# The feed-forward weights are loaded in five portions during the prologue instead of in one after its convolutions

## The edit

Of the twelve pieces, pieces 0 and 1 are now issued when the convolutions of the first round are done (pro_conv1 at 2), 2 and 3 after the second round, 4 and 5 after the third, 6 and 7 after the fourth, and only the four down pieces 8 to 11 after the fifth, where all twelve were issued before. The issues stand between the halo copies and edge fills of GpSimd's program. The function load_weights is unchanged (L1080), and so are all waits for the weights.

```diff
--- before.py
+++ after.py
@@ -1124,6 +1124,10 @@
                                 var2, rstd2, shift2)
 
             steps = {"norm1": norm1, "norm1q": norm1q, "xbeta": xbeta, "norm2": norm2, "normq": normq}
+            hold(pool, pro_conv1, 2)
+            load_weights(0, 2)
+            hold(pool, pro_conv1, 4)
+            load_weights(2, 2)
 
             hold(pool, pro_band, 36)
             hold(pool, pro_out2, 2)
@@ -1134,11 +1138,15 @@
                                     ).then_inc(pro_halo, 1)
             hold(pool, pro_conv2, 2)
             nc.gpsimd.memset(l1_odd[:, :, LW - 1:LW], 0.0).then_inc(pro_edge, 1)
+            hold(pool, pro_conv1, 6)
+            load_weights(4, 2)
             hold(pool, pro_band, 54)
             hold(pool, pro_conv2, 3)
             nc.gpsimd.memset(l1[:, :, 0:1], 0.0).then_inc(pro_edge, 1)
+            hold(pool, pro_conv1, 8)
+            load_weights(6, 2)
             hold(pool, pro_conv1, 10)
-            load_weights(0, PIECES)
+            load_weights(8, 4)
             pool.wait_ge(ld_const, 96)
             for t in range(DSUB):
                 xbeta(0, 0, t)
```

## The computation

```python
x = L0_attn_x                                  # (2, 4096, 512) f32
def mixer(x):                                  # wavelet levels around linear attention
    low, highs = x, []
    for _ in range(2):
        l = dwconv(low, h_filter)[:, ::2]; h = dwconv(low, g_filter)[:, ::2]
        highs.append(h); low = l
    low = linear_attention(low, 16)            # q = k = elu(h) + 1, v = h
    for h in reversed(highs):
        up_l = repeat(low, 2, axis=1); up_h = repeat(h, 2, axis=1)
        low = dwconv(up_l, h_synth) + dwconv(up_h, g_synth)
    return layer_norm(x + low, norm_gamma, norm_beta)
def ffn(x):                                    # weights are int32, scaled by 1/127
    gate = einsum('bsd,hd->bsh', x, w_gate / 127)      # w_gate, w_up (1536, 512)
    up   = einsum('bsd,hd->bsh', x, w_up / 127)
    return einsum('bsh,dh->bsd', silu(gate) * up, w_down / 127)   # w_down (512, 1536)
x = layernorm(x + mixer(x))
x = layernorm(x + ffn(x))
```

## The kernel as it stood

| | |
|---|---|
| median of 3 executions | 1289.84 us (1288.71 to 1292.55) |
| the profiled execution | 1288.71 us, span 1286.9 us |
| TensorE busy | 1238.5 us (96%) |
| VectorE busy | 981.1 us (76%) |
| ScalarE busy | 688.6 us (54%) |
| GpSimd busy | 365.6 us (28%) |
| DMA packets in GpSimd's queue (q0) | 4.72 MB written, 2.1% of the 16 engines' span |
| DMA packets in SyncE's queue (q1) | 81.81 MB, 19.7% of the 16 engines' span |

### Profiler output for the unedited kernel

One profiled execution on the slowest core, in us unless ns is written; L12 is line 12 of the kernel. 1 busy time (PEld: TensorE's weight loads), 2 busy tenths in 40 slices (PEclk: granted clock), 3 DMA queues, 4 the chain that ended last, 5 costly groups with the idle time before them and its releaser, 6 DMA issues.

```text
span 1286.9 us, 19447 instructions
## 1 busy us (share of the span) xinstructions
PE 1238.5 (96%) x6000; PEld 637.3 (50%) x6000; DVE 981.1 (76%) x1921; ACT 688.6 (54%) x1427; POOL 365.6 (28%) x794
## 2 busy tenths in 40 slices
PE   8998899989999999989999999999999999999998
PEld 6876444445444444445444444444444444444443
DVE  7988799959999599975998479946997499935231
ACT  6854653467445763467544663466445663466332
POOL 0025314144132431243241431233132424043101
PEclk9999899999999999999999999999999999999999
DMA  7694610017000320015000220013000400010000
GB/s 244 209 218 93 194 37 33 2 58 222 16 33 24 128 78 25 9 40 175 18 33 9 102 88 26 9 50 131 16 33 24 155 17 33 0 64 2 25 9 33
DMA packets 47269, 87.36 MB, mean 68 GB/s; under 512 B 8400, under 2 KB 24016, under 8 KB 46304
## 3 DMA queue, kind: packets, MB, share of 16 engines
q1 hardware_dynamic: 45472, 81.81, 19.7%
q0 software_dynamic: 1728, 4.72, 2.1%
HBM read 66.04 MB, written 25.19 MB: 71 GB/s over the span
## 4 chain that ended last, share of the span: by engine, by line
PE 38%; issue 20%; DVE 14%; ACT 8%; POOL 8%; DVEq 0%; POOLq 0%; ACTq 0%
PE ps_up L575 6%; PE ps_up L576 6%; PE ps_gate L575 6%; PE ps_gate L576 6%; PE ps_down L593 5%; PE ps_down L594 5%; DVE low L1187 3%; DVE hid L1542 3%; POOL rs L1118 3%; DVE h_f L1555 2%; DVE s_chan L1187 2%; ACT junk L1030 1%; ACT junk_r L845 1%; PE ps_y L559 1%; POOL rs L1115 1%
## 5 line engine op out<-in xcount | busy, mean ns | idle before, releaser
L575 PE MATMUL ps_gate<-x_hi,w 128*128 128x512 f16 x768 | 292.1, 380 | 3.1 <-DVE x_lo L1350 2.4
L575 PE MATMUL ps_up<-x_hi,w 128*128 128x512 f16 x768 | 291.4, 379 | 0.8 <-DVE h_f L1555 0.5
L576 PE MATMUL ps_gate<-x_lo,w 128*128 128x512 f16 x768 | 292.1, 380 | 0.0
L593 PE MATMUL ps_down<-w,hid 128*128 128x512 f16 x768 | 291.9, 380 | 0.0
L594 PE MATMUL ps_down<-w,hid 128*128 128x512 f16 x768 | 291.7, 380 | 0.0
L576 PE MATMUL ps_up<-x_lo,w 128*128 128x512 f16 x768 | 291.3, 379 | 0.0
L1555 DVE SCALAR_TENSOR_TENSOR h_f<-ps_up,h_f 128x512 f32<-128x512 f32 x192 | 130.8, 684 | 148.0 <-ACT h_f L1048 90.0
L1048 ACT ACTIVATE h_f<-ps_gate 128x512 f32<-128x512 f32 x192 | 111.7, 586 | 90.3 <-PE ps_gate L576 90.2
L1040 ACT ACTIVATE hid<-h_f 128x512 f16<-128x512 f32 x192 | 119.8, 624 | 72.2 <-DVE h_f L1555 71.7
L1542 DVE TENSOR_TENSOR hid<-h_f,hid 128x512 f16<-128x512 f32 x192 | 143.5, 748 | 3.3 <-ACT hid L1040 1.5
L575 PEld LDWEIGHTS ps_up<-x_hi,w 128*128 128x128 f16 x768 | 75.3, 98 | 93.6 <-DVE h_f L1555 3.4
(11 more groups left out here) (249 smaller groups left out, 1891.6 us busy)
## 6 DMA issues: line engine op xcount, KB each, us to landing
xt<-x_tok SPq DMA_DIRECT2D x64, 256.0 KB, 2.7
out<-z SPq DMA_DIRECT2D x64, 256.0 KB, 2.0
xa<-x_chan SPq DMA_DIRECT2D x28, 515.0 KB, 5.5
xb<-x_chan SPq DMA_DIRECT2D x7, 2060.0 KB, 8.3
w<-weights POOLq DMA_DIRECT2D x12, 384.0 KB, 11.8
q_in<-q_scratch SPq DMA_DIRECT2D x7, 518.0 KB, 8.2
h_in<-h_scratch SPq DMA_DIRECT2D x7, 518.0 KB, 9.2
h_scratch<-h SPq DMA_DIRECT2D x7, 512.0 KB, 10.9
```

The lines of the kernel that those rows point to most:

```text
L575: pe.matmul(ps_gu[k % 2][g][:, :], w, x1_hi[:, b, c, :], start=(c == 0), stop=False)
L576: mm = pe.matmul(ps_gu[k % 2][g][:, :], w, x1_lo[:, b, c, :], start=False, stop=(c == NC - 1))
L593: pe.matmul(ps_d[t % 2][:, :], h_hi[:, k, t * P:(t + 1) * P], w, start=(k == 0), stop=False)
```

## A guess before measuring

TensorE was taken to bound the prologue and almost everything behind it. With 0 us gained and 0 to 4 us lost to DMA contention, about 1 us likeliest, the forecast was 1290.8 us, range 1286.0 to 1296.5.

## Measured

Change in run time: +0.56%.

The changed kernel takes 1298.41 us (median of 5, 1297.37 to 1299.98) against 1291.92 us for the kernel before (median of 5, 1288.71 to 1292.77). The ratio, worked out over the executions and not from the two medians, is 1.0056, 95% interval 1.0040 to 1.0074. The two profiled executions lie further apart than the medians, 1299.54 and 1288.71 us, so sizes read from their traces are those of this pair.

What follows compares the result with a forecast made beforehand.

Steps and rivals of the forecast that it cites:

- Nothing gained: Prologue, 70 to 106 us: an earlier copy frees GpSimd and the DMA engines, but nothing on the path waited; 0 us gain.
- The rival that a lighter load between 70 and 106 us would speed up the close: Heavy DMA traffic slows VectorE or the prologue's closing; without it some 5 us go, to 1285 us; chance 0.15 faster.
- One reading of the profile: Around the change's end, TensorE's one long wait, before the first gate product, is on VectorE's x_lo.
- Where the loss arises: Prologue rounds: early pairs fall beside loads of the next x block and stores of keys, whose landing ScalarE awaits.
- How much reaches TensorE: Prologue: about half the delay reaches TensorE; 0 to 4 us lost, about 1 us in the likeliest case.
- The failed step: Prologue rounds: ScalarE and VectorE have some idle time, so about half of the delay was taken as reaching TensorE.
- The gap of 5.75 us: Prologue: between the keys' store issued at 55.94 us and ScalarE taking the buffer at 61.69 us.
- A price for each pair: Prologue: a pair at about 55 us can delay the keys' store 1 to 4 us; that at 41 us likewise.

## Review

### Why the prediction was wrong on the size, and what the time went into

**The main cause.** The prologue reuses one tile for the keys in every round, and ScalarE may overwrite it only when its store has landed. The early weight pieces share the DMA engines with these stores. In the changed kernel the three stores took 9.5, 8.3 and 13.9 us, against 7.6, 5.6 and 7.7 us in the kernel before, and all lay on the chain that set the end. With a second tile for the keys, which takes away this wait and leaves the transfers as they are (the stores still took 9.1, 9.7 and 10.2 us), the changed kernel took 1290.54 us against 1291.19 us for the kernel before, a ratio of 0.9995 (0.9984 to 1.0005), where with one tile the ratio was 1.0056. The same tile on the kernel before changed nothing (0.9998). With the early issues kept but copying only 16 columns each the kernel took 1290.7 us, so it is the bytes and not GpSimd's work.

**Nothing gained: right.** The prediction counted 0 us for freeing GpSimd and the DMA engines after the convolutions. GpSimd began its beta additions 6 us earlier and then waited 23.15 us for ScalarE. The rival that a lighter load between 70 and 106 us would speed up the close, to 1285 us, got no support; that time lay below the prediction's own range, which began at 1286.0 us. One reading of the profile was incomplete: beside the wait of 2.4 us ahead of the first gate product TensorE had one of 3.0 us for ScalarE in the close. It was 1.9 us after the change, and no part of the argument hangs on it.

**Where the loss arises: right.** The prediction named the pairs at about 41 and 55 us beside the keys' stores, and the loads of x. The changed kernel has ScalarE waiting 7.5 us in all on those stores (1.4 us before) and TensorE 1.3 us on a load of x. The wait on x is there with two key tiles too, where nothing was lost.

**How much reaches TensorE: wrong.** The prediction gave 0 to 4 us in all, with about half hidden in idle time of ScalarE and VectorE, and 1 us in the likeliest case. The medians moved 6.5 us (1291.92 to 1298.41); another 2.1 us of the miss are the base, as the prediction started from 1289.84 us. The failed step is the idle time. The profile of before showed gaps on both engines, but they are gaps within a closed loop: the store lands, ScalarE makes the next keys, VectorE sums them, and SyncE issues the next store. The gap of 5.75 us that the prediction saw between the store issued at 55.94 us and ScalarE's next write of the tile was the store itself, which took 5.6 us. In the changed kernel the part outside the store took 58.09 - (40.76 + 9.48) = 7.85 us. A round of TensorE took 14.45 us in the kernel before (its convolutions start at 33.08 and 47.53 us), so a store may take 14.45 - 7.85 = 6.6 us before the loop sets the pace. In the kernel before, the store that held ScalarE was issued at 40.44 us and landed in 7.6 us. The next went out 15.50 us later, and the one after that 13.46 us later: on average 14.48 us, no slack left. So what the pairs add to the stores is passed on whole: the first two stores together took 4.5 us longer after the change, and with 0.3 us that the first was already late, this is the 4.80 us by which the fourth round's store slipped (74.20 against 69.40 us). The second tile works because it gives each store two rounds.

**The last round: left out.** The prediction priced the pairs of the rounds and not the last portion. In the kernel before the last store was issued at 69.40 us, 0.64 us ahead of the weights. In the changed kernel the store had slipped to 74.20 us and the issue of the four down pieces only to 72.06 us, and the store landed in 13.9 us instead of 7.7 us. ScalarE waited 3.67 us for it. These are the landmarks in the three traces:

| us from the start | before | changed | changed, two key tiles |
|---|---|---|---|
| store of the fourth round's keys issued | 69.40 | 74.20 | 71.30 |
| TensorE's third pair of attention products | 85.02 | 94.55 | 87.42 |
| first gate product | 134.55 | 144.39 | 135.17 |

By that store 4.80 us are lost, and up to the attention products, which are 94.55 - 85.02 = 9.53 us late, another 4.73 us; at the first gate product the difference is 9.84 us. Behind it the iterations run at the same pace to within 1 us, so all of it is in the end. With the last portion held back until that store had landed, the store took 6.7 us, and the stretch from its issue to the attention products was 1.9 us longer than in the kernel before instead of 4.73 us. But the store itself was issued later still, at 75.10 us, and the ratio came only to 1.0044 (1.0029 to 1.0059), an interval that overlaps with that of the full change. So the share of the last round in the measured time is not settled. Nor does the order alone set how long this store takes: in the kernel before with a second tile it went out 1.15 us ahead of the weights and still took 12.3 us, at no loss.

**A second dependence of this kind: missed.** ScalarE also waits for the stores of h2. In the changed kernel it stood 3.4 us at 41.30 us, which the profile puts down to GpSimd's L1140, although its program waits there for the store of h2 issued at 34.66 us. The kernel before had no such wait. With two key tiles this wait is there too (3.1 us), and the kernel is as fast as before, so in that kernel it costs nothing. But the keys' stores are not the only way to lose time. With only the pairs of rounds 1 and 2 early the ratio was 1.0038 (1.0015 to 1.0062), and in the slowest of its executions, the profiled one, the keys' store of 40.93 us took only 7.5 us and still the next one went out 18.2 us later. Around that time TensorE waited 2.4 us for x, its granted clock then was 0.66 between 40 and 45 us, and ScalarE waited 3.4 us for h2. Why other executions of that kernel took as little as 1288.76 us stays open.

**A price for each pair: wrong.** The prediction gave each pair 1 to 4 us of its own. With only the pairs of rounds 3 and 4 early the ratio was 1.0090 (1.0065 to 1.0114), no less than with all four. There a pair followed 0.8 us behind a store, and the next stood wholly ahead of one. For the store issued at about 41 us the profiled executions, one of each kernel, are in order: with no whole pair beside it, it took 7.4 to 7.7 us in four kernels; with a pair 3.0 us behind it 7.7 us, with one 2.2 us behind it 9.1 and 9.5 us, and with one 0.8 us behind it 10.45 us.

The Trainium skill, DMA: Bandwidth & Descriptors, section "Queues, rings and completion order", says that each DMA engine takes turns between the queues that have work for it, a packet at a time. By that rule a store shares its engines with weight pieces that were issued later as well as earlier, and the traces agree: the store issued at 40.76 us, 2.2 us ahead of a pair, took 9.48 us where it had taken 7.6 us.

### What to carry to other kernels

Before moving a transfer into a stretch that looks as if it had room, list the transfers whose landing somebody waits for there, stores of reused tiles above all, and work out the period of each loop that they close. Idle time on the engines of such a loop is not slack if the loop's period equals the round. If a store's landing is in the loop, a second tile can make the room: here it made the early loads free, though it did not make them worth anything, since nobody had waited for the weights.

### What the runs showed of the hardware that was not expected

GpSimd's queue stopped after seven issues in every kernel, however early the first ones were and however small. Before the change it issued seven pieces, idled 19.80 us and issued five. After the change the seventh went out at 57.52 us and the eighth at 64.77 us, although the first six had been issued by 44.06 us and a piece landed in 7.4 us (median). With copies of 16 columns the eighth still waited 4.24 us. What it waited for shows in the landings: in all eight profiled kernels the eighth copy went out 0.4 us after the seventh had landed (landed at 93.40 and issued at 93.79 us in the kernel before, 64.37 and 64.77 us in the changed one, 60.83 and 61.22 us with 16 columns). A small copy bought no earlier issue than the end of the seventh. No engine waited for the weights in these cases, so this cost nothing here.

TensorE's granted clock fell after the new wait. This is the timeline of TensorE in the changed kernel:

```profile
94.55 0.70 PE L695 MATMUL ps_y<-den,spread 16*128 16x259 f32 x2 [4.49 <-DVE x L1436]
...
98.54 1.50 PE L727 MATMUL ps_down<-h_in,h_f 128*128 128x129 f32 x6
...
102.53 0.83 PE L727 MATMUL ps_down<-h_in,h_f 128*128 128x129 f32 x6
```

TensorE had waited 4.49 us, and between 90 and 100 us its granted clock was 0.77, so part of that stretch ran at the lower level (1.2 instead of 2.4 GHz). Six products took 1.50 us, and the same six shapes took 0.83 us at full clock 4 us later. From the third pair of attention products to the first product at L746 TensorE needed 104.77 - 94.55 = 10.22 us against 91.92 - 85.02 = 6.90 us before. Most of these 3.3 us were given back in waits further on, since the difference is 12.85 us at that point and 9.84 us at the first gate product.
